# Cross-attention and expert FFN: the low part of the split keys is subtracted on VectorE in place of GpSimd

## What was changed

The three subtractions of a batch leave GpSimd's program and are put into VectorE's, each at a place of its own: chunk 0 behind `normalize`, chunk 1 behind `residual`, chunk 2 behind the second value copy. Operands, semaphore counts and the DMA transfers stay as they are.

```diff
-            def last_part(kb, par, j):
-                m0, mn = KCH[j]
-                pool.wait_ge(k_steps, kb * 2 * KC + 2 * j + 2)
-                nc.gpsimd.tensor_tensor(kparts[par][:, 2, m0:m0 + mn], krest[j][:, 0:mn],
-                                        kparts[par][:, 1, m0:m0 + mn], ALU.subtract).then_inc(k_split, 1)
...
             def batch(b, other, rows_before, queries):
-                last_part(b + 1, other, 0)
                 if queries:
                     query_norm(b + 2)
                 if rows_before is not None:
                     check_sums(b - 1)
-                last_part(b + 1, other, 1)
-                if rows_before is not None:
                     row_norm(b - 1)
                     add_rows(b - 1, other, rows_before)
-                last_part(b + 1, other, 2)
-                if rows_before is not None:
                     store_rows(b - 1, b - 1, other)
...
+            def low_keys(kb, par, j):
+                m0, mn = KCH[j]
+                dve.wait_ge(k_steps, kb * 2 * KC + 2 * j + 2)
+                nc.vector.tensor_tensor(kparts[par][:, 2, m0:m0 + mn], krest[j][:, 0:mn],
+                                        kparts[par][:, 1, m0:m0 + mn], ALU.subtract).then_inc(k_split, 1)
...
                 if previous:
                     normalize(b - 1, job(b, "OT", kind))
+                if keys:
+                    low_keys(b + 1, other, 0)
                 if queries:
                     query_variance()
...
                 if previous:
                     rlink = residual(b - 1, b - 1, job(b, "O", kind))
+                if keys:
+                    low_keys(b + 1, other, 1)
                 take_values(b, 2, job(b, "V2", kind))
...
                     split_keys(b + 1, other, 2, job(b, "K2", kind))
                     take_values(b + 1, 1, job(b, "V1", kind))
+                    low_keys(b + 1, other, 2)
                 if previous:
                     y_norm(b - 1, other)
                     take_yT(job(b, "R0", kind))
...
             split_queries(0, 0, job(0, "Q", "before"))
+            for j in range(2):
+                low_keys(0, 0, j)
             split_keys(0, 0, 2, *early("K2"))
+            low_keys(0, 0, 2)
```

More of the change, by code:

```diff
@@ L367, in batch @@
                     check_sums(b - 1)
-                last_part(b + 1, other, 1)
-                if rows_before is not None:
                     row_norm(b - 1)
                     add_rows(b - 1, other, rows_before)
-                last_part(b + 1, other, 2)
-                if rows_before is not None:
                     store_rows(b - 1, b - 1, other)
             query_norm(0)
-            for j in range(KC):
-                last_part(0, 0, j)
             query_norm(1)
```

## The computation

```python
def _L0_xattn_ref(x1, x2, wq, wk, wv, wo, bo):
    q = (x1 @ wq.T).reshape(b, n, HEADS, HEAD_DIM).transpose(0, 2, 1, 3)
    k = (x2 @ wk.T).reshape(b, m, HEADS, HEAD_DIM).transpose(0, 2, 1, 3)
    v = (x2 @ wv.T).reshape(b, m, HEADS, HEAD_DIM).transpose(0, 2, 1, 3)
    dots = jnp.einsum('bhnd,bhmd->bhnm', q, k) * SCALE
    attn = jax.nn.softmax(dots, axis=-1)
    ...
x = x + _L0_xattn_ref(_layernorm(x, axis=-1), ctx_1024, ...)
x = x + _L0_ffn_ref(_layernorm(x, axis=-1), ...)   # expert = argmax of the centroid logits
```

## The kernel as it stood

| | |
|---|---|
| time, median of 3 runs | 942.67 us (941.37 to 944.04) |
| the profiled execution's own time / its span | 942.64 us / 940.8 us |
| granted TensorE clock, mean | 0.974 |
| TensorE (PE) busy | 851.2 us, 90% |
| ScalarE (ACT) busy | 609.5 us, 65% |
| VectorE (DVE) busy | 512.9 us, 55% |
| GpSimd (POOL) busy | 293.1 us, 31% |
| the low-part subtraction on GpSimd (L308) | 96 instructions, 106.2 us |
| chain that ended last, by engine | PE 62%, DVE 14%, issue 10%, POOL 5% |

### Profiler output for the unedited kernel

One profiled execution on the slowest core, in us unless ns is written; L12 is line 12 of the kernel. 1 busy time (PEld: TensorE's weight loads), 2 busy tenths in 40 slices (PEclk: granted clock), 3 DMA queues, 4 the chain that ended last, 5 costly groups with the idle time before them and its releaser, 6 DMA issues.

```text
span 940.8 us, 38834 instructions
## 1 busy us (share of the span) xinstructions
PE 851.2 (90%) x14337; PEld 562.1 (60%) x14338; DVE 512.9 (55%) x1666; ACT 609.5 (65%) x643; POOL 293.1 (31%) x524
## 2 busy tenths in 40 slices
PE   5799999999999999999999999999999999937993
PEld 3456656566656556656565666666666666627893
DVE  6355665655556556656556556565565665452231
ACT  2467777777676776767676767767677677723451
POOL 3123323232232333232222332223333222222664
PEclk8899999999999999999999999999999999977997
DMA  7655555656555555555555565555555555666661
GB/s 180 151 133 132 124 125 141 141 140 143 133 126 125 139 140 131 134 126 128 122 136 141 140 142 136 130 124 134 140 134 136 128 129 123 180 178 201 197 189 29
DMA packets 145327, 130.78 MB, mean 139 GB/s; under 512 B 66754, under 2 KB 131341, under 8 KB 145164
## 3 DMA queue, kind: packets, MB, share of 16 engines
q1 hardware_dynamic: 139000, 121.58, 53.6%
q0 software_dynamic: 3136, 5.08, 2.0%
q10 hardware_dynamic: 3156, 3.69, 1.3%
HBM read 41.24 MB, written 8.68 MB: 53 GB/s over the span
## 4 chain that ended last, share of the span: by engine, by line
PE 62%; DVE 14%; issue 10%; POOL 5%; SPq 5%; DMA 2%; DVEq 1%; POOLq 0%; ACT 0%; ACTq 0%
PE ps L1164 20%; PE ps L1125 12%; PE ps L1081 11%; PE ps L1062 10%; DVE arena L674 3%; DVE arena L683 3%; POOL out_x L412 3%; POOL arena L409 2%; SPq L444 1%; PE ps L1088 1%; PE ps L1073 1%; SPq L427 1%; DVE arena L704 1%; PE ps L1068 1%; PE ps L1106 1%
## 5 line engine op out<-in xcount | busy, mean ns | idle before, releaser
L552 ACT ACTIVATE arena<-ps 128x1200 f32<-128x1200 f32 x512 | 571.4, 1169 | 252.1 <-PE ps L1125 251.9
L1164 PE MATMUL ps<-arena 128*17 128x200 f32 x6144 | 311.7, 336 | 0.0
L1164 PEld LDWEIGHTS ps<-arena 128*17 128x17 f32 x6144 | 154.5, 97 | 127.0 <-issue 60.7
L1125 PE MATMUL ps<-arena 64*128 64x100 bf16 x6144 | 195.4, 206 | 5.1 <-DMA arena<-arena 3.1
L1125 PEld LDWEIGHTS ps<-arena 64*128 64x128 bf16 x6144 | 156.0, 94 | 54.6 <-issue 25.6
L308 POOL TENSOR_TENSOR arena<-arena 128x512 bf16<-128x512 f32 (+1 forms) x96 | 106.2, 1106 | 223.0 <-DVE arena L690 223.0
L1062 PE MATMUL ps<-arena,wk_s 128*128 128x512 f32 (+1 forms) x192 | 106.2, 637 | 16.7 <-DMA arena<-in_ctxT 9.0
L704 DVE COPY arena<-ps 128x512 f32<-128x512 f32 (+1 forms) x96 | 62.0, 646 | 101.1 <-PE ps L1081 101.1
L1081 PE MATMUL ps<-wv_s,arena 128*128 128x128 f32 (+1 forms) x768 | 116.2, 291 | 0.0
L674 DVE CAST arena<-ps 128x512 bf16<-128x512 f32 (+1 forms) x96 | 63.2, 659 | 94.1 <-PE ps L1062 94.1
L352 POOL DMA_INDIRECT y_dram<-row,slot_i x32 | 33.9, 1061 | 228.9 <-DVE slot_i L794 211.4
(11 more groups left out here) (111 smaller groups left out, 612.8 us busy)
## 6 DMA issues: line engine op xcount, KB each, us to landing
arena<-arena SPq DMA_DIRECT2D x192, 192.0 KB, 3.9
arena<-arena SPq DMA_DIRECT2D x192, 169.0 KB, 3.4
arena<-in_ctxT SPq DMA_DIRECT2D x64, 256.0 KB, 3.6
arena<-arena SPq DMA_DIRECT2D x380, 25.0 KB, 1.9
arena<-in_ctxT SPq DMA_DIRECT2D x32, 210.0 KB, 2.6
arena<-in_pack SPq DMA_DIRECT2D x20, 259.0 KB, 2.8
arena<-y_dram SPq DMA_DIRECT2D x32, 128.5 KB, 2.6
arena<-in_pack ACTq DMA_DIRECT2D x12, 259.0 KB, 3.4
```

Of the source, the lines that this page charges most:

```text
L552: nc.scalar.activation(probs[u % PSLOTS], ps[:, r:r + UB, 0:4 * N], ACT.Exp, scale=SCALE)\
L1125: return nc.tensor.matmul(ps[:, bank, c * N:(c + 1) * N], ks[t // HT][rows, j, t % HT * P:(t % HT + 1) * P], qs[t // HT][rows, j, :], star ...
L1164: last = nc.tensor.matmul(ps[q:q + VW, O_BANK, c:c + 2 * N], va[:, t, p, :], probs[u % PSLOTS][:, k, i * 2 * N:(i + 1) * 2 * N], start=(t ...
```

## A guess before measuring

TensorE sets the end in the batches, its output projection waiting 13.5 us in all for VectorE. 30 batches times 0.35 us, 10.5 us, less about 1 us, gave 952 us, 1.0% slower; range 945 to 958 us.

## On the chip

The edit cost 1.1% of the run time.

The kernel after the change takes 952.93 us (median of four runs; 952.04 to 953.96), the kernel before 943.36 us (median of four, the three runs above among them): the ratio is 1.0108, with a 95% interval of 1.0086 to 1.0130. It became 1.1% slower. The profiled execution has a span of 950.6 us against 940.8 us, 9.8 us more, at a granted TensorE clock of 0.975 against 0.974.

A forecast was written before the change was run, and what follows sets the result against it.

The forecast's parts named there:

- The chain: Chunk 0 ahead of the variance on VectorE: GpSimd's root, query norm, second key chunk and TensorE's output projection come later, 0.35 us.
- 0.69 us of delay: VectorE, chunk 0's subtraction of 512 columns: moves the variance and the query norm behind it by 0.69 us.
- 0.34 us of slack: VectorE's wait for the second key chunk: 0.34 us, used up by the delay, leaving 0.35 us.
- batches with more slack: Over the 30 batches: some have more slack, so about 1 us comes off the 10.5 us.
- The duration: VectorE's subtraction of 512 columns: about 0.69 us, as the same operation from PSUM takes.
- The two harmless places: Chunk 1 falls into the wait for values; chunk 2 delays row norm and copy about 0.6 us; neither counted as cost.
- the relief of GpSimd: GpSimd loses the subtractions, but no long wait is for a low part, so this gives nothing back.
- The way to another end: GpSimd answers the norms sooner and TensorE's order has hidden slack: time stays at 942.5 us; chance of the same 0.10.

## Afterwards

### Why the prediction was right

The main cause: the subtraction of the first key chunk was put ahead of the query variance (of the queries' layer norm) on VectorE, on the chain that TensorE's output projection waits for in each batch. That wait rose from 13.5 to 23.3 us over 30 batches, 9.8 us, and the span rose by 9.8 us (940.8 to 950.6). With that one chunk alone moved the kernel took 953.23 us against 944.67 us; with the other two alone moved it took 944.80 us; with all three moved, but the first chunk placed behind the copy of the transposed output, 944.58 us.

The chain, as the prediction told it. The prediction said that the delayed variance delays GpSimd's root, the query norm, the cast of the second key chunk and so the output projection. The trace shows each link: from the start of the normalization's products the variance moved from 0.40 to 1.00 us, the query norm from 1.52 to 2.13, the cast from 2.60 to 3.00.

The size. The prediction took 0.69 us of delay less 0.34 us of slack, 0.35 us in each of 30 batches, and about 1 us off for batches with more slack: 952 us, where 952.93 us was measured. Per batch the wait rose by 9.8 / 30 = 0.33 us. Both terms were somewhat too large, and that their errors cancelled was luck.

- The delay was 0.60 us for the variance and 0.61 us for the query norm, not 0.69, though the subtraction itself took 0.686 us: the next instruction on VectorE began about 0.08 us before the record of the subtraction ends.
- The slack was not all used up. The idle time ahead of the casts of 512 columns fell from 50.7 to 42.7 us, and all 8.0 us of it lie at the 29 casts of the second chunk between 60 and 820 us: 0.40 us ahead of each in the mean before, 0.12 us after. So 0.28 us was used. After the change TensorE no longer holds this cast up, and what fills the remaining 0.12 us no run shows. The query norm's 0.61 less 0.28 is the 0.33 measured. With all of the 0.34 us that the prediction read in one batch, 0.61 would have given 0.27.
- The batches did have more slack than the one that was read, 0.40 against 0.34 us in the mean, but the 0.12 us that stayed unused outweighs this.

The duration. The prediction priced the subtraction on VectorE by its sister from PSUM (0.691 us), and it took 0.686. The Trainium skill, "VectorE: DVE Perf Modes", in the section on the TRN2 errata, gives (N + 151) / 0.96 ns for an f32 addition of two tensors, an estimate of 691 ns for 512 columns; the trace agrees within 1%, here with one bf16 input and a bf16 output.

The two harmless places. The prediction counted nothing for the second and third chunks, and nothing for the relief of GpSimd. With only these two on VectorE, the ratio to the kernel before was 0.9997 (0.9984 to 1.0010), though VectorE was busy for 37.7 us more and GpSimd for 68.2 us less (293.1 to 224.9). The third chunk does delay the row norm and the copy behind it, but TensorE is then busy with value products: in one batch after the change the copy ends at 331.43 us, and the products run from 330.69 to 331.90.

The way to another end. The prediction's counter-case was a shift absorbed because GpSimd, free of its subtractions, answers the norms sooner and TensorE's order has hidden slack. It did not happen. GpSimd answered no sooner: from the start of the variance to the query norm it took 1.12 us before and 1.13 us after. With the first chunk two instructions further on the shift is absorbed (944.58 us), but in VectorE's own waits: the subtraction fills the wait for GpSimd's root, and the 0.13 us by which the query norm is still late goes into the wait ahead of the second key chunk. One instruction further on, right behind the variance, it is absorbed only in part: the kernel took 947.92 us, and GpSimd's addition ahead of the root took 0.53 us beside the subtraction in place of 0.19.

The Trainium skill, "GPSIMD Engine Reference", section "Engine selection", puts elementwise work of two inputs on VectorE, because GpSimd is about twice as slow. The trace agrees that VectorE is the faster, by 1.69 and not by 2 (1106 against 656 ns). The kernel still became slower: none of the waits in the trace of the kernel before is for GpSimd's low parts, and the first chunk's subtraction now delays the chain above.

### What to carry to other kernels

Price a moved operation by where it lands in the receiving engine's order, not by that engine's busy share: the same 63 us of VectorE work cost 9.8 us, or nothing that could be measured with the first chunk's share two instructions further on. Put it where the engine already waits for a neighbour's answer, behind the instruction that asks for that answer, and look at what the neighbour does beside it: right behind the request the subtraction still cost about 3 us, because GpSimd's addition became slower beside it. Do not count the whole idle time ahead of an instruction as slack: here 0.12 of 0.40 us stayed unused. And before taking work off an engine, look whether anyone waits for it: here the subtraction was 1.69 times faster on the new engine, and that gained nothing.

### What the runs showed of the hardware

GpSimd's addition of one column (100x1) took 189 ns in the median in the kernel before and in the kernel after. With VectorE's subtraction placed so that it starts between the variance and this addition, the median was 532 ns. All 32 records of the line in the kernel before, and then in that run (duration: min, median, max):

```profile
L321 POOL TENSOR_TENSOR x_var<-x_mv,eps_s x32: 184/189/191, 6.0 to 765.8; 100x1 f32<-100x1 f32 x32
```

```profile
L314 POOL TENSOR_TENSOR x_var<-x_mv,eps_s x32: 185/532/548, 6.0 to 770.4; 100x1 f32<-100x1 f32 x32
```

In one batch of that run the delayed addition ends at 314.27 us (it starts at 313.74 and takes 0.53), just behind the end of the subtraction (313.57 + 0.66 = 314.23). In the kernel with the first chunk behind the copy, another GpSimd addition (100x16) starts beside the subtraction. There it took 339 ns in the median, and 207 ns in the kernel before:

```profile
L308 POOL TENSOR_TENSOR s_all<-s_all,s_sum x32: 218/339/365, 60.8 to 839.2; 100x16 f32<-100x16 f32 x32
```

In one batch it too ends just behind the subtraction (313.94 + 0.34 = 314.28, against 313.52 + 0.68 = 314.20). GpSimd's root (100x1), which started before the subtraction there, kept its 0.57 us. That points to an addition held until VectorE's instruction with two SBUF inputs ends, but no run isolates it, and it does not explain everything: the addition behind, which starts at 314.25, after the subtraction's end, took 286 ns in the mean in place of 208. Which resource they share, and whether it is the start or the reading that is held, stays open. The Trainium skill, "VectorE: DVE Perf Modes", section "Two Vector instructions with no wait between them", notes that VectorE's second SBUF read interface is shared with GpSimd; no run here shows the interface itself.
